# Self attention: part of the softmax denominators summed by accumulating DMAs

## What was changed

Six key tiles of each step (`CARRIED`) are summed into one more buffer, `carried`, by DMAs that GpSimd issues: the first copies its tile, the other five add theirs to what is there. Each waits for the one before it. GpSimd adds the other ten tiles with nine additions. No tile is summed by TensorE directly; `sum_added` sums `added` and `carried`. The query buffers go from four to three, and their load waits for a later point. The scaling of the step before comes after tile 7 instead of 8.

```diff
-    QBUF, PBUF = 4, 7
+    QBUF, PBUF = 3, 7
-    DIRECT = (6, 10, 13, 15)
-    ADDED = [kt for kt in range(KT) if kt not in DIRECT]
+    CARRIED = (3, 6, 8, 10, 12, 14)
+    ADDED = [kt for kt in range(KT) if kt not in CARRIED]
-    COPY_AT, SUM_AT, SPLIT_AT, SPREAD_AT, SCALE_AFTER = 1, 1, 2, 4, 8
+    COPY_AT, SUM_AT, SPLIT_AT, SPREAD_AT, SCALE_AFTER = 1, 1, 2, 4, 7
+        carried = sb("carried", [P, GROUP, CHUNK])
...
+            def carry(s, kt):
+                n = len(CARRIED) * s + CARRIED.index(kt)
+                if kt == CARRIED[0]:
+                    past(pool, l_done, s)
+                    pool.dma_start(carried[:], probs[(s * KT + kt) % PBUF][:]).then_inc(carried_in, 16)
+                else:
+                    pool.wait_ge(carried_in, 16 * n)
+                    pool.dma_start(carried[:], probs[(s * KT + kt) % PBUF][:], accum_op=ALU.add).then_inc(carried_in, 16)
+
             for s in range(ALL_STEPS):
                 total = added[s % 2][:]
-                for i, kt in enumerate(ADDED):
-                    if i == 0:
-                        continue
+                for kt in range(1, KT):
                     g = s * KT + kt
                     pool.wait_ge(exped, GROUP * (g + 1))
+                    if kt in CARRIED:
+                        carry(s, kt)
+                        continue
+                    i = ADDED.index(kt)
...
-                    past(sp, pv_done, (s - 1) * KT)
+                    past(sp, pv_done, s * KT - 2)
                     load_q(s + 2)
...
-                if kt in DIRECT:
-                    if kt == DIRECT[0]:
-                        past(pe, inv_steps, 3 * s - 2)
-                    for h in range(GROUP):
-                        last = pe.matmul(psum[h * DH:(h + 1) * DH, L_BANK, :], ones[:],
-                                         probs[g % PBUF][:, h, :], start=(kt == DIRECT[0]), stop=False)
                 last.then_inc(pv_done, 1)
 
             def sum_added(s):
                 pe.wait_ge(adds, (s + 1) * ADDS)
-                for h in range(GROUP):
-                    last = pe.matmul(psum[h * DH:(h + 1) * DH, L_BANK, :], ones[:], added[s % 2][:, h, :],
-                                     start=False, stop=True)
+                pe.wait_ge(carried_in, 16 * len(CARRIED) * (s + 1))
+                past(pe, inv_steps, 3 * s - 2)
+                for i, part in enumerate((added[s % 2], carried)):
+                    for h in range(GROUP):
+                        last = pe.matmul(psum[h * DH:(h + 1) * DH, L_BANK, :], ones[:], part[:, h, :],
+                                         start=(i == 0), stop=(i == 1))
                 last.then_inc(l_done, 1)
...
                     past(act, pv_done, g - PBUF + 1)
-                    if g >= PBUF and (g - PBUF) % KT in ADDED:
-                        step, which = (g - PBUF) // KT, ADDED.index((g - PBUF) % KT)
-                        act.wait_ge(adds, step * ADDS + max(which, 1))
+                    step, used = divmod(g - PBUF, KT)
+                    if g >= PBUF and used in ADDED:
+                        act.wait_ge(adds, step * ADDS + max(ADDED.index(used), 1))
+                    elif g >= PBUF:
+                        act.wait_ge(carried_in, 16 * (len(CARRIED) * step + CARRIED.index(used) + 1))
```

More of the change, by code:

```diff
@@ L493, in self_attention @@
         o_stored = [sem(f"o_stored{i}") for i in range(2)]
-        ones_made = sem("ones_made")
+        ones_made, carried_in = sem("ones_made"), sem("carried_in")
         block = ctx.enter_context(nc.Block())
```

## The computation

```python
q = _ln(q, g_sa, b_sa)
q = q + _mha(q, q, q, sa_wq, sa_wk, sa_wv, sa_wo)
# in _mha, for every head:
scores = jnp.einsum('bhqd,bhkd->bhqk', qh, kh) / jnp.sqrt(jnp.float32(dh))
attn = jax.nn.softmax(scores, axis=-1)
o = jnp.einsum('bhqk,bhkd->bhqd', attn, vh)
```

## The kernel as it stood

| | before |
|---|---|
| time, median of 2 | 3953.71 us (3950.14 to 3957.28) |
| the profiled execution's own time; its span | 3953.24 us; 3951.4 us |
| busy over the span: TensorE, VectorE, ScalarE, GpSimd | 3638.8, 2420.2, 1604.7, 1976.6 us |
| busy from 1000 to 1200 us, in the self attention: TensorE, VectorE, ScalarE, GpSimd | 197.17, 152.46, 121.72, 190.43 us |
| granted TensorE clock from 1000 to 1200 us | 1.00 |
| share of the DMA engines from 1000 to 1200 us | 0.18 |

### Profiler output for the unedited kernel

The page is one execution under the profiler, slowest core; times in us unless marked ns, Lnnn a source line. Parts: engine busy times, 40 slices in busy tenths (PEclk is TensorE's granted clock), DMA queues, the critical chain, the costliest instruction groups (busy, mean ns, idle before and its releaser), DMA issues. The chain is left out here.

```text
span 3951.4 us, 51919 instructions
## 1 busy us (share of the span) xinstructions
PE 3638.8 (92%) x19968; PEld 2370.6 (60%) x19968; DVE 2420.2 (61%) x3817; ACT 1604.7 (41%) x2905; POOL 1976.6 (50%) x557
## 2 busy tenths in 40 slices
PE   7997999999999999999995799886999999968887
PEld 6883444444444444444442577764888888856665
DVE  5546777777777777777752565654434443236666
ACT  2211666666666666666663233333211111123433
POOL 0002999999999999999994122211000100013233
PEclk9996999999999999999997899998999999989999
DMA  5545102020202012020002110102200000031111
GB/s 208 205 189 132 28 15 65 20 65 22 65 16 61 22 34 54 15 65 20 22 6 93 45 65 32 53 22 78 80 22 22 22 21 22 11 130 56 42 52 43
DMA packets 115665, 221.09 MB, mean 56 GB/s; under 512 B 5725, under 2 KB 22109, under 8 KB 112402
## 3 DMA queue, kind: packets, MB, share of 16 engines
q1 hardware_dynamic: 110962, 209.59, 17.1%
q10 hardware_dynamic: 4512, 8.91, 0.7%
HBM read 134.08 MB, written 83.89 MB: 55 GB/s over the span
## 5 line engine op out<-in xcount | busy, mean ns | idle before, releaser
L546 POOL TENSOR_TENSOR b_added<-b_added,b_probs 128x2048 f32<-128x2048 f32 x320 | 1467.0, 4584 | 62.3 <-ACT b_probs L712 24.7
L725 DVE TENSOR_REDUCE b_part_max<-b_psum 128x1 f32<-128x512 f32 x2048 | 1253.3, 682 | 387.5 <-PE b_psum L613 382.5
L712 ACT ACTIVATE b_probs<-b_psum 128x512 f32<-128x512 f32 x2048 | 1043.3, 617 | 670.6 <-PE b_psum L628 657.2
L613 PE MATMUL b_psum<-b_k_stack,b_q_stack 96*128 96x512 f32 x2048 | 886.5, 440 | 46.1 <-DMA b_k_stack<-k_hi_scratch 26.4
L628 PE MATMUL b_psum<-b_q_stack,b_k_stack 98*128 98x512 f32 x2048 | 796.2, 408 | 6.7 <-ACT b_probs L712 3.8
L613 PEld LDWEIGHTS b_psum<-b_k_stack,b_q_stack 96*128 96x128 f32 x2048 | 393.8, 192 | 447.8 <-DVE b_part_max L725 193.3
L638 PE MATMUL b_psum<-b_probs,b_v 128*32 128x512 f32 x4096 | 506.7, 601 | 0.0
L628 PEld LDWEIGHTS b_psum<-b_q_stack,b_k_stack 98*128 98x128 f32 x2048 | 387.1, 189 | 164.7 <-ACT b_probs L712 124.4
L1601 ACT ACTIVATE m_relu<-m_psum,m_b 128x512 f32<-128x512 f32 x128 | 88.3, 690 | 542.7 <-PE m_psum L115 535.5
L1514 POOL TENSOR_TENSOR m_rstd<-m_veps,minus_half 128x4 f32<-128x4 f32 x8 | 11.6, 1447 | 572.7 <-DVE m_veps L1629 572.7
L1660 DVE CAST m_hidden_hi<-m_relu 128x512 fp32r<-128x512 f32 x128 | 54.4, 425 | 346.5 <-ACT m_relu L1601 346.5
(11 more groups left out here) (209 smaller groups left out, 5300.0 us busy)
## 6 DMA issues: line engine op xcount, KB each, us to landing
b_q_stack<-q_hi_scratch SPq DMA_DIRECT2D x64, 256.0 KB, 4.4
b_k_stack<-k_hi_scratch SPq DMA_DIRECT2D x16, 1024.0 KB, 13.1
a_xin<-x ACTq DMA_DIRECT2D x8, 1024.0 KB, 9.4
xn_scratch<-a_xn SPq DMA_DIRECT2D x8, 1024.0 KB, 6.1
q_hi_scratch<-a_qThi SPq DMA_DIRECT2D x8, 1024.0 KB, 4.0
q_lo_scratch<-a_qTlo SPq DMA_DIRECT2D x8, 1024.0 KB, 6.1
k_hi_scratch<-a_kThi SPq DMA_DIRECT2D x8, 1024.0 KB, 4.2
k_lo_scratch<-a_kTlo SPq DMA_DIRECT2D x8, 1024.0 KB, 8.8
```

Source lines behind the costliest of these rows:

```text
L546: pool.tensor_tensor(total, first_term, probs[g % PBUF][:], ALU.add).then_inc(adds, 1)
L613: pe.matmul(psum[:, UNIT_BANKS + n % UB, :], qst[s % QBUF][0:STACK, h, t * P:(t + 1) * P], kst[b][0:STACK, h, c * 512:(c + 1) * 512], star ...
L712: act.activation(probs[g % PBUF][:, h, :], psum[:, SCORE_BANKS + n % SB, :], ACT.Exp, scale=SCALE).then_inc(exped, 1)
L725: dve.tensor_reduce(part_max[s % 2][:, u // CHUNKS, u % CHUNKS:u % CHUNKS + 1], psum[:, UNIT_BANKS + n % UB, :], AX.X, ALU.max).then_inc(u ...
```

## On the chip

Slower: a run takes 3.8% more time than it did.

| | before | after |
|---|---|---|
| time, median of 2 | 3953.71 us | 4102.35 us (4097.93 to 4106.78) |
| ratio to before, 95% interval | | 1.0375 (1.035 to 1.040), slower |
| the profiled execution's span | 3951.4 us | 4096.1 us |
| busy from 1000 to 1200 us: TensorE, VectorE, ScalarE, GpSimd | 197.17, 152.46, 121.72, 190.43 us | 182.46, 143.79, 115.97, 158.99 us |
| one step of the self attention | 54.3 us | 58.55 us |

The change costs 149 us. The step of before is the distance of its denominators' matmuls (L652) from one step to the next, 54.3 us in nearly every step. The step of after is the mean distance between the first DMAs (L538) of two steps: they are issued from 395.6 to 2210.7 us, 31 steps in 1815.1 us, and single steps take 54.2 to 63.7 us. 32 x 4.25 us is 136 us, so nearly all of the loss lies in this stage.

What follows compares the result with a forecast made beforehand. The prediction took TensorE and GpSimd as both nearly full in self attention. Saving 2.6 us on TensorE in each of 32 steps, 83 us, with GpSimd no longer binding and the chain hidden, gave 3872 us, range 3850 to 4015.

Steps and rivals of the forecast that it cites:

- Three of four groups of denominator matmuls leave TensorE, 2.6 us a step, 83 us.: Self attention, TensorE: four direct groups of 0.86 us leave each step, one returns; 2.6 us a step, 83 us saved.
- Three query buffers cost nothing.: Query load with three buffers: asked for about six pairs before it is needed, takes 4.4 us, so costs nothing.
- An issue holds GpSimd for about 1 us; nine additions and six issues leave it slack.: Self attention, GpSimd: additions and scaling 42.6 us, with six issues of about 1 us 48.6 us; no longer binds.
- The chain of DMAs costs nothing up to a landing of 6.6 us and is back at the old step at 7.3; I expect 6 to 6.5.: DMAs awaited on GpSimd's queue: step 51.7 us up to a 6.6 us landing, 54.3 at 7.3; 6 to 6.5 expected.
- its own formula: GpSimd queue: 10.2 us from tile 3 to 6, 14.8 from 14 to next 3; elsewhere longer of work or landing.
- four short hops: Hops between carried tiles 6 to 14 on GpSimd's queue; at a landing of 8.5 us they become 34 us.
- its way to the other side: GpSimd's DMA chain: accumulating megabyte lands after 8.5 us, step 59 us, kernel about 4100; slower by over 2%: 0.27.

## Looking back

### Why the prediction was wrong: the hop that was taken as one undisturbed landing

The prediction was 3872 us with a range of 3850 to 4015, on four steps. 4102.35 us were measured. The main cause: each of the five accumulating DMAs of a step is waited for on GpSimd's in-order queue, one landing is 6.9 us even when nothing else flies, the single addition in between hides only 4.9 us of it, and the ring that this makes around GpSimd takes 58.55 us a step where TensorE needs 51.7: 54.1 us undisturbed, and 4.5 us for landings that take longer still. With the same DMAs, waits and issues, but copying instead of adding, the landing was 4.6 us and the kernel took 3877.93 us.

- **"Three of four groups of denominator matmuls leave TensorE, 2.6 us a step, 83 us."** Right. With the direct sums gone and no DMAs at all the kernel took 3873.53 us, 82 us less than before.
- **"Three query buffers cost nothing."** Right: the kernel before with that and the later query load alone took 3955.05 us against 3955.4. That is the price of the buffers; what the same load does to a DMA of the chain that flies beside it stood in no step, and is told below.
- **"An issue holds GpSimd for about 1 us; nine additions and six issues leave it slack."** Right and on the safe side: the next addition starts 0.62 us after an issue. An addition that starts right behind the issue of an accumulating DMA took 4.87 us in the median, one later in the step 4.59; with plain copies the median stayed at 4.59.
- **"The chain of DMAs costs nothing up to a landing of 6.6 us and is back at the old step at 7.3; I expect 6 to 6.5."** This is the step that failed, in three places. The landing was above the estimate: 4.6 us for a plain copy in this very chain, 6.9 us for one that adds. The sum took a hop as one landing, where it is a landing and 0.5 us: 7.4 us. With 6.9 us its own formula, 25 us of additions and issues and four short hops, still gives 52.6 us a step, 54 us less than before in the kernel; with hops of 7.4 it gives 54.6, where the undisturbed chain took 54.1. By an estimate from the traces (3878 + 77 us, below) these two alone would have ended near the time before, at 3955 us, inside the range. What took the kernel out of it is the third: the step let every DMA of the chain land as if it flew alone. Landings above the undisturbed 6.9 us cost some 137 us more (85 + 52 below), and the sum had them at nothing without a reason.

What ran can be read off the last step, whose chain has no query load or key load beside it. The issues (start us, us):

```profile
2196.17 0.87 POOL L541 DMA_DIRECT2D b_carried<-b_probs  x1 [1.95 <-DMA b_carried<-b_probs]
...
2210.73 0.61 POOL L538 DMA_DIRECT2D b_carried<-b_probs  x1
...
2220.59 0.88 POOL L541 DMA_DIRECT2D b_carried<-b_probs  x1
...
2228.00 0.89 POOL L541 DMA_DIRECT2D b_carried<-b_probs  x1 [0.70 <-ACT b_probs L724]
...
2235.41 0.87 POOL L541 DMA_DIRECT2D b_carried<-b_probs  x1 [1.95 <-ACT b_probs L724]
...
2242.83 0.87 POOL L541 DMA_DIRECT2D b_carried<-b_probs  x1 [1.96 <-DMA b_carried<-b_probs]
...
2250.24 0.87 POOL L541 DMA_DIRECT2D b_carried<-b_probs  x1 [2.01 <-DMA b_carried<-b_probs]
```

From one last issue to the next: 14.6 us of additions, 9.9 us of two additions, and four hops of 7.4 us, 54.1 us in all. The step before the change took 54.3. So even undisturbed the ring gives back all that TensorE saved. The rest of the loss is company. With the later loads of keys and values cut to almost nothing the step was 56.7 us and the kernel 4050.67 us; the 2.7 us above 54.1 are mostly landings of 7 to 9 us in the middle of the step, and 1.5 of them stand at the fifth DMA (8.3 us in the median). In that run's trace the fifth DMA landed after 8.8 us in the median of the 23 steps in which a query load flew beside it, and after 6.9 us in the 9 in which none did. No run took the query load away, so that share is read from the trace and not shown by an experiment; what lengthens the other landings stays open. The key loads themselves cost 52 us: beside them the last DMA of six steps lands after 15 to 18 us. In time per kernel, over the 3878 us of the plain copies with their step of 51.67 us: about 77 us for the undisturbed ring (32 x 2.4, to a step of 54.07), some 85 us for the longer landings (32 x 2.67, to 56.74), 52 us for the key loads; 214 of 224 us. The first two are estimates from steps of the traces, the third is the difference of two runs.

Two readings that mislead here. First, TensorE waits in front of the denominators' matmuls, up to 13 us, and it looks as if they stood too early. Placed 6 us later, with the steps behind them, the kernel took 4118.21 us, no less than with the change alone: the wait only moved to the freeing of the probability buffers. In a ring the wait shows wherever the slack ends. Second, the granted TensorE clock is 0.94 from 1000 to 1200 us where it was 1.00, and the denominators' matmuls behind the wait took 1.06 us in the median where they took 0.59: the lower of its two levels, 1.2 of 2.4 GHz, after the engine had stood still for up to 13 us. It comes behind the wait. With the plain copies, whose landings are shorter, the clock was 1.00 again; what it adds on top of the ring was not separated.

The prediction named a chain of slow landings as its way to the other side and priced it at 4100 us. The mechanism was that one; that the time is so close is luck. It took landings of 8.5 us, where undisturbed ones are 6.9, and left out the half microsecond of each hop and the collisions: the four short hops took 32.4 us in the mean where it had 34, and the rest of the step 26.1 where it had 25.

That the spacing is what fails shows with five carried tiles and two additions between any two DMAs: the ordinary step took 51.7 us, as with the plain copies, and the kernel 3938.83 us, 0.9956 (0.9942 to 0.997) of before. It gained only 16 us against before. By its trace that is because GpSimd then has about 52 us of work in a step and cannot take up a landing of 14 to 15 us beside a key load; no run took the key loads from this kernel.

The Trainium skill, "DMA: Bandwidth & Descriptors", section "Anatomy of one DMA — SWDGE (gpsimd) path", fits a DMA issued by GpSimd as 2.0 us plus bytes over 436e3; for this megabyte that is an estimate of 4.4 us, and the trace agrees for the plain copy, with 4.6 us. The Trainium skill, "Collectives: The Full Stack", section "The bandwidth ceiling: the fold count and why AG ≠ RS ≠ AR", says of the reduce-scatter of several cores that it is slower than a plain copy not by the cycles of the addition but because the addition needs two source reads, both on the same ring. Carried over to this DMA, that is the bytes counted twice, and by both together the estimate is 4.4 + 2.4 = 6.8 us; the trace has 6.9. That it is the second read was not tried by itself.

### What to carry to other kernels

When work moves from an engine to DMAs that depend on each other, price the chain, not the traffic: one hop is a landing plus the time to the next issue, at the landing of that kind of DMA and beside the loads that fly with it, and it has to fit under the work that the waiting queue has in between. If it does not, the in-order queue that holds the wait becomes a ring, and its period, added up from issue to issue, is the step. Look for the longest landing too: where the queue has no slack it is paid for. With five carried tiles the steps at the six loads of keys were 50 us longer in all than the other steps.

### What the runs showed of the hardware

- A DMA of 128 rows of 8 KB from SBUF to SBUF, issued by GpSimd, landed after 4.6 us as a copy and after 6.9 us when it added to its target; the issue was 0.61 us long for the copy and 0.87 us for the addition, and in both cases the next addition of GpSimd started 0.6 us behind its start. The next issue that waited for a landing came 0.5 us behind it.
- Beside four 1 MB loads of keys and values an accumulating DMA of 1 MB landed after 15 to 18 us.
- A query load of 256 KB went from 4.4 us to a median of 7.4 us to landing beside the accumulating DMAs.
- An accumulating DMA landed after 8.8 us in the median when a query load of 256 KB flew beside it, and after 6.9 us when none did (the fifth of each step, with next to no key loads).
- GpSimd's addition of 128x2048 took 4.87 us in the median when it started right behind an accumulating DMA's issue and 4.59 us later; behind a copy's issue it took 4.6. By the records the accumulating DMA's issue ends 0.25 us after that addition has started, which is about the difference, so the extra time may be the issue's and not the addition's; that was not tried.
